# Attention logits formed with the products as stationary operand, first tile's products beside the last qkv chunk

**Profile.** How to read it: one execution, slowest core, us unless ns; L and a number is a source line. 1 busy time by engine, 2 the same in 40 slices (tenths; PEclk the granted TensorE clock), 3 DMA queues, 4 the chain that set the end, 5 groups by cost and what they waited for, 6 DMA issues and landing times.

```text
span 1905.7 us, 19199 instructions; the slowest of 8 cores (1875.0 to 1905.7 us)
## 1 busy us (share of the span) xinstructions
PE 1572.4 (83%) x5976; PEld 1004.0 (53%) x5976; DVE 1236.0 (65%) x2675; ACT 867.8 (46%) x1552; POOL 702.2 (37%) x647
## 2 busy tenths in 40 slices
PE   5976779899989889999999847777776777779986
PEld 4854544554545445578788634443333333377643
DVE  4536566676767667588566517778776777653494
ACT  2544344444544454333677444345443444453243
POOL 0005544655545544000000015366666666510054
PEclk8997989999999999999999978999998899989988
DMA  8877699999999899102455497589997999840002
GB/s 209 270 227 261 206 300 323 296 320 324 296 305 319 277 321 334 56 34 75 148 204 183 149 255 268 198 288 318 296 328 261 314 319 321 277 185 23 0 1 88
DMA packets 160276, 437.17 MB, mean 229 GB/s; under 512 B 19747, under 2 KB 36773, under 8 KB 159023
## 3 DMA queue, kind: packets, MB, share of 16 engines
q0 software_dynamic: 84384, 307.93, 48.9%
q1 hardware_dynamic: 54111, 88.81, 15.6%
q10 hardware_dynamic: 21680, 39.22, 5.4%
HBM read 375.58 MB, written 60.32 MB: 229 GB/s over the span
## 4 chain that ended last, share of the span: by engine, by line
PE 38%; DMA 21%; issue 13%; DVE 13%; POOL 9%; ACT 4%; SPq 1%; another core or an unknown queue 1%; POOLq 0%; ACTq 0%; DVEq 0%
DMA arena<-tab,idxw 12%; DVE arena L1877 9%; PE ps L731 8%; PE ps L733 8%; PE ps L732 8%; POOL arena L657 6%; PE ps L826 4%; DMA hp<-tab,idxw 3%; DMA hq<-tab,idxw 3%; PE ps L847 2%; PE ps L994 2%; ACT arena L1314 2%; PE ps L803 1%; POOL hp L657 1%; DMA xbuf<-in_x 1%
## 5 line engine op out<-in xcount | busy, mean ns | idle before, releaser
L1877 DVE SCALAR_TENSOR_TENSOR arena<-arena,coefw 128x256 f32<-128x256 f32 x1302 | 532.8, 479 | 234.9 <-ACT arena L1314 195.2
L657 POOL DMA_INDIRECT arena<-tab,idxw x434 | 484.2, 1116 | 414.6 <-DVE arena L1877 279.8
L826 PE MATMUL ps<-arena,w2s 128*128 128x512 f32 x1152 | 552.7, 625 | 10.7 <-ACT arena L1299 6.2
L1314 ACT ACTIVATE arena<-arena,coefw 128x256 f32<-128x256 f32 x434 | 213.3, 507 | 394.3 <-DMA arena<-tab,idxw 322.4
L803 PE MATMUL ps<-ident,arena 128*128 128x128 f32 x1152 | 173.6, 299 | 231.3 <-DVE arena L1877 178.0
L826 PEld LDWEIGHTS ps<-arena,w2s 128*128 128x128 f32 x1152 | 222.8, 204 | 242.0 <-issue 233.1
L803 PEld LDWEIGHTS ps<-ident,arena 128*128 128x128 f32 x1152 | 142.3, 153 | 312.3 <-DVE arena L1877 211.8
L1299 ACT ACTIVATE arena<-ps 128x512 f32<-128x512 f32 x288 | 153.9, 585 | 82.2 <-PE ps L803 59.5
L712 POOL TENSOR_TENSOR gnt<-gnt,half 128x2 f32<-128x2 f32 (+1 forms) x3 | 3.1, 1039 | 357.1 <-DVE gnt L2268 355.9
L1877 DVE SCALAR_TENSOR_TENSOR arena<-hq,coefw,arena 128x256 f32<-128x256 f32 x240 | 98.5, 478 | 27.4 <-ACT arena L1314 20.7
L847 PE MATMUL ps<-xbuf,w1s 128*128 128x512 f32 x256 | 114.7, 593 | 0.8 <-DVE xbuf L1894 0.8
(11 more groups left out here) (331 smaller groups left out, 2531.0 us busy)
## 6 DMA issues: line engine op xcount, KB each, us to landing
xbuf<-in_x SPq DMA_DIRECT2D x36, 512.0 KB, 8.9
x<-xbuf ACTq DMA_DIRECT2D x32, 512.0 KB
xbuf<-x SPq DMA_DIRECT2D x8, 2048.0 KB
x<-xbuf ACTq DMA_DIRECT2D x8, 2048.0 KB
xbuf<-in_x SPq DMA_DIRECT2D x7, 2048.0 KB
tab<-hq SPq DMA_DIRECT2D x32, 256.0 KB, 6.0
tab<-arena SPq DMA_DIRECT2D x32, 256.0 KB, 4.7
arena<-tab,idxw POOLq DMA_INDIRECT x434
```

Of the source, the lines that this page charges most:

```text
L657: nc.gpsimd.indirect_dma_start(out=ring[place].rearrange("p a b -> p (a b)"), out_offset=None, in_=tab_rows, in_offset=bass.IndirectOffset ...
L826: mm = pe.matmul(ps[:, 4 + m, :], w2s[:, k, c, m * P:(m + 1) * P], sampT[:, (u * TAPS + k) % 2, c, :], start=(k == 0 and c == 0), stop=(k ...
L1314: mul = nc.scalar.activation(samp[:, (u * TAPS + k) % 2, s, :], ring[place][:, 0, :], ACT.Copy, scale=coefw[:, u, 0, s * TAPS + k:s * TAPS ...
L1877: step = nc.vector.scalar_tensor_tensor(dst, ring[PLACES[name][t * UNITS + n]][:, j, :], coefw[:, u, j, s * TAPS + k:s * TAPS + k + 1], ds ...
```

**Old kernel.**

| what | value |
|---|---|
| time, median of 3 (range) | 1926.68 us (1917.62 to 1959.64) |
| profiled execution, its own time | 1907.56 us |
| span of the slowest core (all cores) | 1905.7 us (1875.0 to 1905.7 us) |
| busy, TensorE | 1572.4 us, 83% |
| busy, VectorE | 1236.0 us, 65% |
| busy, ScalarE | 867.8 us, 46% |
| busy, GpSimd | 702.2 us, 37% |
| mean granted TensorE clock of this core | 0.936 |
| 1786 to 1806 us: TensorE, VectorE, ScalarE, GpSimd busy | 18.00, 14.63, 2.86, 0.00 us |
| 1806 to 1816 us: the same | 6.57, 6.95, 2.39, 0.00 us |
| 1816 to 1862 us: the same | 40.88, 40.94, 21.68, 25.85 us |
| 1862 to 1890 us: the same | 20.75, 13.45, 12.46, 18.60 us |

**Task.**

```python
def _L3_conv_ref(x, w_conv1, bn1_s, bn1_b, wq, bnq_s, bnq_b, wk, bnk_s, bnk_b, wv, bnv_s, bnv_b, pos_h, pos_w, bnatt_s, bnatt_b, w_conv3, bn3_s, bn3_b):
    B, CIN, H, W = (16, 1024, 32, 32)
    WIDTH = 256
    OUT = 1024
    HEADS = WIDTH // 8
    KS = 3
...
    def self_att(x, wq, bnq_s, bnq_b, wk, bnk_s, bnk_b, wv, bnv_s, bnv_b, pos_h, pos_w, bnatt_s, bnatt_b):
        b, c, h, w = x.shape
        d = c // HEADS
        q = jax.nn.relu(bn(conv1x1(x, wq), bnq_s, bnq_b))
        k = jax.nn.relu(bn(conv1x1(x, wk), bnk_s, bnk_b))
        v = bn(conv1x1(x, wv), bnv_s, bnv_b)
        unfold_k = unfold3x3(k)
        pos = (pos_h + pos_w).reshape(1, c, KS * KS, 1, 1)
        kp = (unfold_k + pos).reshape(b, HEADS, d, KS * KS, h, w)
        qh = q.reshape(b, HEADS, d, h, w)
        attn = jnp.einsum('bgdhw,bgdkhw->bgkhw', qh, kp)
        attn = jax.nn.softmax(attn, axis=2)
        v_unf = unfold3x3(v).reshape(b, HEADS, d, KS * KS, h, w)
        out = jnp.einsum('bgdkhw,bgkhw->bgdhw', v_unf, attn).reshape(b, c, h, w)
        return jax.nn.relu(bn(out, bnatt_s, bnatt_b))
    residual = x
    h = jax.nn.relu(bn(conv1x1(x, w_conv1), bn1_s, bn1_b))
    h = self_att(h, wq, bnq_s, bnq_b, wk, bnk_s, bnk_b, wv, bnv_s, bnv_b, pos_h, pos_w, bnatt_s, bnatt_b)
    h = bn(conv1x1(h, w_conv3), bn3_s, bn3_b)
    return jax.nn.relu(h + residual)
```

**Patch.** The product becomes the stationary operand: for each product and each group of 128 pixels one matmul has the 128x128 block of the product stationary and 16 columns of `headstrip` moving, so that the logits come out with pixels on partitions. There are 72 such matmuls in a tile for 18 before; the copies by ScalarE and the 12 transposes are gone. In the first tile, the 12 products of taps 0 to 5 are formed after the v of the second chunk, and TensorE takes two of them after each of the six matmul groups of the last qkv chunk. The second tile's maximum and subtraction move from the start of its own step to before the last three weighed products of the step of the first tile.

```diff
--- before.py
+++ after.py
@@ -350,7 +350,6 @@
         xw1 = view(arena, KB * CIN + 2 * KB * WPX, KI - XW0, WPX)
         xw = [xw0[:, k, :] for k in range(XW0)] + [xw1[:, k, :] for k in range(KI - XW0)]
         h1w_parts = [view(arena_r, KB * CIN + i * KB * WPX, KB, WPX) for i in range(2)]
-        logit = [spare[:, 0, :], spare[:, 1, :], w2flat[0:2 * HG, 8 * TP:9 * TP]]
         kprod = w2flat[:, 0:4 * TP].rearrange("p (k n) -> p k n", k=4)
         vprod = w2flat[:, 4 * TP:8 * TP].rearrange("p (k n) -> p k n", k=4)
 
@@ -995,7 +994,7 @@
                                        xw[k][:, j * CPX:(j + 1) * CPX], start=(i == 0), stop=(i == KI - 1))
                 mm.then_inc(sem("T_c1"), 1)
 
-            def window_qkv(j):
+            def window_qkv(j, between=lambda i: None):
                 px = slice(j * CPX, (j + 1) * CPX)
                 pe.wait_ge(sem("T_ml"), j + 1)
                 for i in range(3):
@@ -1007,6 +1006,7 @@
                                           qkv_low[:, i, c, m * P:(m + 1) * P], h1w_parts[0][:, c, px], h1w_parts[1][:, c, px],
                                           c == 0, c == KB - 1)
                         mm.then_inc(sem("T_qk"), 1)
+                        between(i * KB + m)
 
             def step2(t, u, prev):
                 def after(k):
@@ -1039,30 +1039,14 @@
 
             def logits(t, u, j):
 
-                k, c = divmod(j, KB)
-                m = 2 * HG if k == TAPS - 1 else P
-                at = P - HG - (k % 4) * 2 * HG - c * HG
                 if j == 0:
                     pe.wait_ge(sem("H_sub"), t * 4 + 4)
+                    pe.wait_ge(sem("T_mid"), CHUNKS * KB)
                 pe.wait_ge(sem("H_pd"), t * 18 + (j + 1))
-                pe.matmul(ps[0:m, k // 4, :], headstrip[:, at:at + m], kprod[:, (u * 18 + j) % 4, :],
-                          start=(k % 4 == 0 and c == 0), stop=(c == KB - 1 and (k % 4 == 3 or k == TAPS - 1)))\
-                    .then_inc(sem("H_lg"), 1)
-
-            def turn_logits(t):
-
-                pe.wait_ge(sem("H_lt"), t * 3 + 3)
                 for s in range(SUB):
-                    for i in range(3):
-                        m = P if i < 2 else 2 * HG
-                        tr = pe.transpose(ps[:, s, i * P:i * P + m], logit[i][0:m, s * P:(s + 1) * P],
-                                          ident[0:m, 0:m])
-                    tr.then_inc(sem("H_px"), 1)
-
-            def first(t, u):
-                for j in range(KB * TAPS):
-                    logits(t, u, j)
-                turn_logits(t)
+                    mm = pe.matmul(ps[:, s, j * HG:(j + 1) * HG], kprod[:, (u * 18 + j) % 4, s * P:(s + 1) * P],
+                                   headstrip[:, P - HG:P], start=True, stop=True)
+                mm.then_inc(sem("H_lg"), 1)
 
             def first_groups(t):
 
@@ -1109,8 +1093,6 @@
                         tail3(t - 1, 4 + j // 3)
                 if prev:
                     pe.wait_ge(sem("H_rs"), (t - 1) * KI + (KI + 8))
-                if more:
-                    turn_logits(t + 1)
 
             def drain(t, u):
                 first_groups(t - 1)
@@ -1187,13 +1169,19 @@
                 window_conv1(j)
                 if j:
                     window_qkv(j - 1)
-            window_qkv(CHUNKS - 1)
+            def logits_of(i):
+                for j in (2 * i, 2 * i + 1):
+                    logits(0, 0, j)
+
+            window_qkv(CHUNKS - 1, logits_of)
+            for j in range(2 * 3 * KB, KB * TAPS):
+                logits(0, 0, j)
 
             pe.wait_ge(sem("w3_ld"), 64)
 
             pe.wait_ge(sem("T_qev"), 2 * KB * CHUNKS)
             pe.wait_ge(sem("T_vev"), KB * CHUNKS)
-            pipelined(first, step, drain, NTQ)
+            pipelined(lambda t, u: None, step, drain, NTQ)
 
         @block.scalar
         def _(act):
@@ -1596,20 +1584,10 @@
                                     ACT.Relu, bias=t_, scale=s)
                         last.then_inc(sem("T_qev"), 1)
 
-            def keep_logits(t, i):
-
-                act.wait_ge(sem("H_lg"), t * 18 + (min(8 * i + 8, 18) + 4))
-                m = P if i < 2 else 2 * HG
-                nc.scalar.activation(logit[i], ps[0:m, i, :], ACT.Copy).then_inc(sem("H_lt"), 1)
-
             def exps(t):
                 for s in range(SUB):
                     act.wait_ge(sem("H_sub"), t * 4 + (s + 1 + 4))
                     nc.scalar.activation(lg[:, s, :], lg[:, s, :], ACT.Exp).then_inc(sem("H_ex"), 1)
-
-            def first(t, u):
-                for i in range(3):
-                    keep_logits(t, i)
 
             def step(t, u, prev, more):
                 def relu(*ms):
@@ -1630,10 +1608,6 @@
                         relu(0, 1, 2)
                     elif j % 3 == 0 and j:
                         relu(j // 3 + 2)
-                    if more and j % 8 == 1 and j > 8:
-                        keep_logits(t + 1, j // 8 - 1)
-                if more:
-                    keep_logits(t + 1, 2)
                 if prev:
                     act.wait_ge(sem("H_c3"), t * KI + 0)
                 for c in range(KB):
@@ -2306,10 +2280,12 @@
                                         shifted(hq, c, t, k), ALU.mult).then_inc(sem("H_pv"), 1)
 
             def less_max(t):
+                dve.wait_ge(sem("H_lg"), t * 18 + (18 + 4))
                 for s in range(SUB):
-                    dve.wait_ge(sem("H_px"), t * 4 + (s + 1))
                     nc.vector.tensor_reduce(mx[:, s, :], taps_last(ps[:, s, 0:TAPS * HEADS]), AX.X, ALU.max)\
                         .then_inc(sem("H_ch"), 1)
+                if t:
+                    dve.wait_ge(sem("H_wd"), t * 18)
                 for s in range(SUB):
                     dve.wait_ge(sem("H_ch"), t * 12 + (s + 1))
                     nc.vector.tensor_tensor(taps(lg[:, s, :]), taps(ps[:, s, 0:TAPS * HEADS]),
@@ -2328,10 +2304,6 @@
                     nc.vector.tensor_tensor(taps(lg[:, s, :]), taps(lg[:, s, :]), heads(rmx, s), ALU.mult)\
                         .then_inc(sem("H_at"), 1)
 
-            def first(t, u):
-                for j in range(KB * TAPS):
-                    product(t, u, j)
-
             def residual3(t, u, m, last=False):
                 residual("H", t, u, own_blocks(t), (4, 5, 6, 3, 4, 5, 6, 3) if last else (4, 5, 6, 3, 3, 3, 3, 3), (m,))
 
@@ -2340,7 +2312,8 @@
                     if more and j < KB * TAPS:
                         product(t + 1, 1 - u, j)
 
-                less_max(t)
+                if t == 0:
+                    less_max(t)
                 for i in range(3):
                     ahead(i)
                 sums(t)
@@ -2349,6 +2322,8 @@
                         residual3(t - 1, 1 - u, i)
                 for j in range(KB * TAPS + 1):
                     ahead(j + 3)
+                    if more and j == KB * TAPS - 2:
+                        less_max(t + 1)
                     if j:
                         weigh(t, u, j - 1)
                     if prev and j % 3 == 1 and j < 14:
@@ -2454,13 +2429,16 @@
                 window_low(j)
                 if j:
                     window_v(j - 1)
+            dve.wait_ge(sem("T_z"), 2)
+            dve.wait_ge(sem("T_qev"), 2 * KB * (CHUNKS - 1))
+            for j in range(2 * 3 * KB):
+                product(0, 0, j)
             window_v(CHUNKS - 1)
-
-
-            dve.wait_ge(sem("T_z"), 2)
+            for j in range(2 * 3 * KB, KB * TAPS):
+                product(0, 0, j)
             dve.wait_ge(sem("T_qev"), 2 * KB * CHUNKS)
             dve.wait_ge(sem("T_vev"), KB * CHUNKS)
-            pipelined(first, step, drain, NTQ)
+            pipelined(lambda t, u: None, step, drain, NTQ)
 
 # ---- launch: the host lays the arrays out and launches once
 def kernel(**inputs):
```

**Outcome.** Run time went up by 2.6%.

| | before | with the change |
|---|---|---|
| median (range) of the first comparison | 1943.16 us (1917.62 to 1976.53, 4 runs) | 2049.05 us (1974.14 to 2060.56, 4 runs) |
| ratio of the comparison | | 1.0264, 95% interval 1.0156 to 1.0372 |
| the same kernel in a second comparison | 1926.01 us (1904.99 to 2024.62, 7 runs) | 1950.52 us (1942.54 to 2039.46, 5 runs) |
| ratio of the second comparison | | 1.0157, interval 1.0009 to 1.0304 |

In some executions the cores of one die run at a lower clock whatever the kernel; the profile after is such a one (cores 0 to 3), so it is read on core 5 of the other die, and ratios are taken from the other executions alone (in the first comparison 1917.62 and 1926.68 us before, 1971.64 and 1974.14 us with the change, not the medians of the table).

What follows compares the result with a forecast made beforehand. TensorE was taken to pace the first tile and VectorE the second; 2.9 us gained, less about 1.4 us of later block output, left 1.5 us, about 0.1%. Forecast 1922 us, range 1906 to 1940.

Steps and rivals of the forecast that it cites:

- One product costs 0.9 us, eight passes at 0.11 us: Logits on TensorE: one product becomes eight passes at 0.11 us, 0.9 us against 0.88 before; 18 cost about 16.2 us.
- First tile, 2.9 us gained: Last attention block, first tile: without gap, copies and transposes, logits end near 1805.8 against first maximum at 1808.80; 2.9 us gained.
- The second tile stays bound by VectorE at 1.68 us a product: Second tile's logits beside weighing: VectorE is full at 1.68 us a period; TensorE's 0.9 us plus 0.6 us of transposes fits.
- The earlier maximum of the second tile delays conv3 by 1.4 us: Maximum and subtraction, 3.1 us, precede the last three weighed products; GpSimd's backlog hides part; block output comes about 1.4 us later.
- The sum with the clock held up, 1.5 us gained: Whole change in the last attention block: what is left of the gain is 1.5 us, about 0.1%.
- The named way to a slower kernel: Logits loads and passes don't overlap: 0.2 us a pass, 1.6 us a product, about 1945 us; slower by over 2%: 0.02.

**Why the prediction was wrong.**

The forecast was 1922 us, practically no change; the kernel became 2.6% slower in one comparison and 1.6% in another (ratios 1.0264 and 1.0157). The last stage, from VectorE's last subtraction that feeds the qkv convolutions (the mark) to the end, rose from 125.5 to 156.0 us on the median core. These 30.5 us are 1.6%.

**Main cause.** With the product stationary and only 16 columns moving, TensorE's granted clock fell from 1.00 to 0.50 of 2.4 GHz soon after the first such matmuls (about 5 us on core 5) and stayed there through both tiles' logits, although the records show the engine busy for 36.97 of 37 us. With 128 columns moving in the same matmuls (and 128 written), and nothing else changed, the clock was 1.00 in the first tile and 0.87 to 0.91 in the stretch of the second (0.91 in the kernel before), and the last stage took 125.6 us: the whole 30 us are gone. With 64 columns it took 129.6 us, the clock changing between the levels within the second tile.

**The step that failed** is the price of the logits matmuls of one product, eight passes at 0.11 us, 0.9 us in all: it was read at full clock, and nothing in the sum stood for a clock that the new matmuls could bring down. A pass took 0.21 us and a product 1.7 us through most of the first tile and all of the second.

- **"One product costs 0.9 us, eight passes at 0.11 us": right at full clock, wrong at the clock that was granted.** The first 16 passes took 1.78 us, 0.11 each, as a row of the kernel before had it (16 in 1.87 us). But that row was a burst of 16 passes among large matmuls at full clock, and its stationary blocks had 96 rows. On core 5, from the 33rd of the 144 passes on, a pass took 0.21 us (64 in 13.67 us).
- **First tile, 2.9 us gained: wrong.** It lost 11 to 15.5 us instead: its first maximum came 40.9 to 43.9 us after the mark, against 28.3 us on six cores and 30.0 on two before. By the rows of core 5, 112 of the 144 passes ran at the low clock (0.21 for 0.11 us: 11.5 us) and so did 24 qkv matmuls between them (0.32 for 0.175 us: 3.5 us), together 15.0 us; the kernel with 128 columns was 14.7 us faster to this point (26.2 against 40.9 us on core 5). With 128 columns the gain on before was 2.1 us: TensorE still idled 0.47 us ahead of the first logits, and a pass took 0.116 us. The interleaving is not to blame: with it undone the first maximum still came after 38.8 to 40.9 us, and alone, in the old form, it was 1.2 us ahead of before. The sum for this tile (start of the last qkv chunk, its matmuls, the logits) is also off by 0.1 us: 1783.2, 6.3 and 16.2 make 1805.7 and not 1805.8, which changes nothing.
- **"The second tile stays bound by VectorE at 1.68 us a product": wrong.** At half clock the logits (8 passes) and four transposes take 2.46 us, so TensorE bounds it and VectorE waits; from the first maximum to the first tile's conv3 took 54.4 us for 39.2. At full clock the step was right: with 128 columns the period was again 1.33 to 1.69 us.
- **The earlier maximum of the second tile delays conv3 by 1.4 us: about right.** With 128 columns GpSimd waited 1.35 us for VectorE ahead of its last three adds, where in the kernel before it added all 16 in one run. Conv3 came 1.0 us later than before on the two cores without low clock in the interleaved products, and 2.6 us later on the six with it.
- **The sum with the clock held up, 1.5 us gained, was too good.** With 128 columns the last stage took 125.6 us on the median core, as before: 2.1 us gained ahead of the first maximum were lost again behind it. The interleaving alone, without the new form, took 123.8. No run shows 16 columns at full clock throughout.
- **The named way to a slower kernel came near the time for another reason.** It had 0.2 us a pass, 1.6 us a product and about 1945 us, with a chance of 0.02; measured were 0.21 and 1.7 us, and 1942.5 to 1950.5 us in the second comparison. But it put the price down to loads that don't overlap with the passes, and 128 columns with the same loads ran at 0.12 us a pass. So the mechanism was not the named one, and that the figures are close is luck.

The Trainium skill, in "TensorE: Matmul & The Clock Gate", section "Part 1: The HAM clock gate", says that a hardware block sets the clock "based on how busy the PE has been recently". The trace agrees in part: in the kernel before, the mean clock was 0.72 from 1806 to 1816 us, in the first softmax, where TensorE was busy for 6.57 of 10 us. But a full busy share in the records did not hold the clock: 36.97 of 37 us busy had 0.50, and the same 197 records up to the first maximum had 0.61 with 16 columns and 1.00 with 128 (core 5).

What stays open: the first comparison's ratio (1.0264) is higher than the 30.5 us of the last stage, though its interval begins at 1.0156; the second gave 1.0157 and its marks were no later than before, so no loss outside the last stage is shown. The kernel with 128 columns took 1917 to 1938 us, and two runs of the kernel before beside it 1897 and 1910 us, with equal last stages. In the other comparisons the kernel before took 1905 to 1927 us, so this is no more than a hint.

**What to carry to other kernels.**

Turning a matmul round so that the large block is stationary and a few columns move saves transposes and copies, but here many such matmuls in a row halved TensorE's clock (0.21 for 0.11 us a pass), and everything else on TensorE (the qkv convolutions and the transposes between them) paid too. Don't price such a form from a short burst of it among large matmuls, and don't read a full busy share as a full clock: read the granted clock of the stretch. If the form is wanted, try to move more columns than are needed; here 112 columns of zeros cost next to no time at full clock (0.116 us a pass against 0.111) and took 30 us off. That only brought the last stage back to where it was before (125.6 for 125.5 us): the old form with the products made earlier was better (123.8 us).

**What was not expected of the hardware.**

- Granted clock 0.50 over 37 us with TensorE shown busy in 36.97 of them, weight loads in 36.97 too: loads and passes of 16 columns didn't hold the clock up.
- Added columns made matmuls faster: 64 passes took 13.67 us with 16 columns and 7.41 us with 128.
- With 64 columns the clock stood at 1.00 through the first tile on all eight cores and was at the low level at the start of the second (24 passes in 5.35 us), after the softmax, in which TensorE was partly idle; on core 4 it came back in the middle of the tile with no change in the instructions (1.81 us, then 1.00 us for a product).
- The fall's moment is not fixed: in one execution of the changed kernel the first maximum came 31.5 us after the mark on one core and 41.0 to 43.4 us on the seven others.
